# A selective-scan stage with its two channel halves side by side: one B and one C broadcast for both, and the decay factors in SBUF

**Trace summary.** One profiled execution on the slowest core, in us unless ns is written; L12 is line 12 of the kernel. 1 busy time (PEld: TensorE's weight loads), 2 busy tenths in 40 slices (PEclk: granted clock), 3 DMA queues, 4 the chain that ended last, 5 costly groups with the idle time before them and its releaser, 6 DMA issues.

```text
span 5049.8 us, 65093 instructions
## 1 busy us (share of the span) xinstructions
PE 4282.3 (85%) x23930; PEld 2053.2 (41%) x23930; DVE 2846.6 (56%) x6761; ACT 2696.0 (53%) x4906; POOL 1208.6 (24%) x1940
## 2 busy tenths in 40 slices
PE   7888768999898889999876778888887998968989
PEld 4212335655421236555541234545543334323333
DVE  3888445655478856664335973544445652356622
ACT  4488643555458764554446544565554673326642
POOL 1100113333210023332023651111122003430024
PEclk8799876898779988998877997899986998969989
DMA  1100102111010011110000000000000100000000
GB/s 47 25 15 14 43 1 64 35 35 33 22 40 16 12 55 35 33 33 16 6 10 0 0 8 8 8 15 8 15 28 23 24 10 0 28 20 21 14 1 9
DMA packets 48030, 104.22 MB, mean 21 GB/s; under 512 B 15064, under 2 KB 15064, under 8 KB 46432
## 3 DMA queue, kind: packets, MB, share of 16 engines
q1 hardware_dynamic: 47712, 100.06, 7.3%
HBM read 40.24 MB, written 1.05 MB: 8 GB/s over the span
## 4 chain that ended last, share of the span: by engine, by line
PE 60%; DVE 19%; ACT 13%; POOL 3%; issue 2%; SPq 1%; DMA 0%; POOLq 0%; DVEq 0%; ACTq 0%
PE PS L446 29%; PE PS L984 8%; PE PS L931 6%; DVE SM L1058 6%; DVE AR L2275 3%; PE PS L963 2%; ACT AR L453 2%; ACT TP L492 2%; PE PS L2455 2%; DVE AR L450 2%; POOL SV L522 2%; PE PS L1622 1%; SPq L915 1%; PE PS L1612 1%; PE PS L1667 1%
## 5 line engine op out<-in xcount | busy, mean ns | idle before, releaser
L1058 DVE TENSOR_REDUCE SM<-PS 128x1 f32<-128x512 f32 (+3 forms) x1792 | 1029.3, 627 | 248.9 <-PE PS L931 157.3
L446 PE MATMUL PS<-AR,WS 128*128 128x512 f32 (+1 forms) x2112 | 1079.8, 651 | 83.6 <-DVE AR L450 30.9
L1032 ACT ACTIVATE AR<-PS 128x1024 f32<-128x1024 f32 (+3 forms) x896 | 825.9, 934 | 327.6 <-PE PS L966 161.6
L453 ACT ACTIVATE AR<-PS 128x512 f32<-128x512 f32 (+8 forms) x777 | 456.5, 596 | 563.3 <-PE PS L446 348.4
L931 PE MATMUL PS<-AR 51*128 51x512 bf16 (+3 forms) x1792 | 523.8, 388 | 163.5 <-DVE SM L1058 99.6
L446 PEld LDWEIGHTS PS<-AR,WS 128*128 128x128 f32 (+1 forms) x2112 | 398.4, 202 | 527.9 <-issue 397.1
L1690 ACT ACTIVATE AR<-PS,SM 128x128 f32<-128x128 f32 x512 | 230.4, 455 | 451.1 <-DVE SM L1756 448.4
L984 PE MATMUL PS<-AR 128*32 128x512 f32 (+3 forms) x3584 | 442.7, 566 | 1.3 <-ACT AR L1032 0.9
L931 PEld LDWEIGHTS PS<-AR 51*128 51x128 bf16 x1792 | 129.5, 94 | 676.6 <-DVE SM L1058 476.9
L963 PE MATMUL PS<-AR 51*128 51x512 bf16 (+3 forms) x1792 | 383.8, 364 | 11.8 <-ACT AR L1032 11.0
L1091 POOL CAST MBT<-SM 128x8 bf16<-128x8 f32 x128 | 28.2, 220 | 1260.2 <-DVE SM L1062 1058.2
(11 more groups left out here) (307 smaller groups left out, 7458.7 us busy)
## 6 DMA issues: line engine op xcount, KB each, us to landing
TP<-RAW SPq DMA_DIRECT2D x512, 64.0 KB, 2.0
AR<-AR SPq DMA_DIRECT2D x768, 32.0 KB
WS<-wall SPq DMA_DIRECT2D x4, 3654.5 KB, 11.1
WS<-wall SPq DMA_DIRECT2D x8, 902.5 KB, 4.5
WS<-wall SPq DMA_DIRECT2D x2, 3334.5 KB, 10.8
WS<-wall SPq DMA_DIRECT2D x1, 2384.0 KB, 8.1
WS<-wall SPq DMA_DIRECT2D x1, 1543.5 KB, 6.2
AR<-pad SPq DMA_DIRECT2D x88, 12.0 KB
```

The costliest lines, as they stand in the source:

```text
L446: t = e.matmul(o, l, r, start=(n == 0), stop=(n == len(pairs) - 1))
L453: return e.activation(o, i, ACT.Copy, scale=1.0)
L1032: e.activation(pv[:, :, off:512], sv[:, :, off:512], ACT.Exp, scale=scale).then_inc(*F.at_exp.up((s, u, p2)))
L1058: e.tensor_reduce(mh[:, at, k0 // 512:k0 // 512 + 1], bank(ring(n + g), m), AX.X, ALU.max, negate=True).then_inc(*F.at_max.up((s, k, i, rr ...
```

**Timings so far.**

- median of 3 runs: 5051.58 us (5050.32 to 5051.8)
- the profiled execution's time, and its span: 5051.58 us, 5049.8 us
- busy in the whole span: PE, DVE, ACT, POOL: 85%, 56%, 53%, 24%
- the scan loop: first scan starts, last addition to MU ends: 2740.2 us, 2983.9 us
- in 2850 to 2960 us of it, busy: PE, DVE, ACT, POOL: 82.4, 100.3, 60.5, 67.2 of 110 us
- TensorE's granted clock in that stretch: 0.94

**Task.**

```python
    dA = jnp.exp(jnp.einsum('bld,dn->bldn', delta, A))          # (2, 1024, 256, 16)
    dBu = jnp.einsum('bld,bln,bld->bldn', delta, Bm, u)
    def step(hst, inp):
        dA_t, dBu_t, C_t = inp
        hst = dA_t * hst + dBu_t
        y = jnp.einsum('bdn,bn->bd', hst, C_t)
        return (hst, y)
    _, ys = lax.scan(step, h0, (dA..., dBu..., Cm...))
    y = ys.transpose(1, 0, 2) + u * D
    y = y * jax.nn.silu(z)
    return y @ out_proj_w
```

**Change tried.** The loop runs over sequence and state, with both halves inside. B and C of a state are broadcast once, and one copy of B in SBUF serves both halves (32 broadcasts and copies of each kind instead of 64). `DA` becomes two buffers, one for each half, in SBUF (in `TP`) instead of one in PSUM. `MY` is two sums in PSUM, one for each half, and VectorE adds both to `MU` at the end of a sequence. The scans, the products, the identity matmuls and the exponentials are as many and as large as before. TensorE's order in one state is: B, the sum of the last state's half 0, C, the sum of the last state's half 1; B of the next sequence's first state comes behind the last sums of the sequence.

```diff
--- before.py
+++ after.py
@@ -2097,13 +2097,12 @@
         MA = SM[:, 128:160]
         DTB = big(1)[0:8, :]
         SOFT = [(slot(3), slot(4), slot(5)), (slot(6), slot(7), AR[:, 24576:25088])]
-        DA = PS[:, 2048:3072]
+        DA = [TP[:, 0:1024], TP[:, 1024:2048]]
         DB = [TP[:, 2048:3072], TP[:, 3072:4096], AR[:, 23552:24576], AR[:, 24576:25600]]
         HS = [big(4)[:, 0:1024], big(4)[:, 1024:2048]]
         BS = [big(1)[:, 0:1024], big(1)[:, 1024:2048]]
         PB_, PC_ = PS[:, 0:1024], PS[:, 1024:2048]
-        MY = PS[:, 3072:4096]
-        STEPS = [(b, d, j) for b in range(2) for d in range(2) for j in range(16)]
+        MY = PS[:, 2048:4096].rearrange("p (d t) -> p d t", d=2)
 
         def l2m_pe(e, w, s, W):
             n, h, y = big(0), big(1), big(1)
@@ -2137,35 +2136,39 @@
                     free[k] = F.ssm_relu.on((s, c, d))
             w.wait_ge(*F.ssm_bc_low.on((s, 3)))
             w.wait_ge(*F.ssm_bc_mid.on((s, 3)))
-            for k in range(-2, len(STEPS) + 1):
-                if 0 <= k < len(STEPS):
-                    b, d, j = STEPS[k]
+            for b in range(2):
+                late = []
+
+                def summed(j, d):
+                    w.wait_ge(*F.ssm_hc.on((s, b, j, d)))
+                    if j == 0:
+                        w.wait_ge(*free[4 + 2 * d])
+                        w.wait_ge(*free[5 + 2 * d])
+                    for o in range(2):
+                        t = e.matmul(MY[:, d, cs(o)], C("I"), DB[(2 * j + d) % 4][:, cs(o)], start=(j == 0), stop=(j == 15))
+                    t.then_inc(*F.ssm_y.up((s, b, j, d)))
+                    if j == 15:
+                        free[4 + 2 * d] = free[5 + 2 * d] = F.ssm_y_added.on((s, b, d))
+
+                for j in range(16):
+                    w.wait_ge(*free[0])
+                    w.wait_ge(*free[1])
+                    for o in range(2):
+                        t = mm(e, PB_[:, cs(o)], (H["J32"][:, j:j + 1].to_broadcast([96, 128]), BC[0:96, 1024 * b + 512 * o:1024 * b + 512 * o + 512]))
+                    t.then_inc(*F.ssm_b.up((s, b, j)))
+                    free[0] = free[1] = F.ssm_b_copied.on((s, b, j))
+                    if j:
+                        summed(j - 1, 0)
                     w.wait_ge(*free[2])
                     w.wait_ge(*free[3])
                     for o in range(2):
                         t = mm(e, PC_[:, cs(o)], (H["J32"][:, 16 + j:17 + j].to_broadcast([96, 128]), BC[0:96, 1024 * b + 512 * o:1024 * b + 512 * o + 512]))
-                    t.then_inc(*F.ssm_c.up((s, k)))
-                    free[2] = free[3] = F.ssm_hc.on((s, k))
-                if k + 2 < len(STEPS):
-                    b, d, j = STEPS[k + 2]
-                    w.wait_ge(*free[0])
-                    w.wait_ge(*free[1])
-                    for o in range(2):
-                        t = mm(e, PB_[:, cs(o)], (H["J32"][:, j:j + 1].to_broadcast([96, 128]), BC[0:96, 1024 * b + 512 * o:1024 * b + 512 * o + 512]))
-                    t.then_inc(*F.ssm_b.up((s, k + 2)))
-                    free[0] = free[1] = F.ssm_b_copied.on((s, k + 2))
-                if k >= 1:
-                    b, d, j = STEPS[k - 1]
-                    w.wait_ge(*F.ssm_hc.on((s, k - 1)))
-                    if j == 0:
-                        w.wait_ge(*free[6])
-                        w.wait_ge(*free[7])
-                    for o in range(2):
-                        t = e.matmul(MY[:, cs(o)], C("I"), DB[(k - 1) % 4][:, cs(o)], start=(j == 0), stop=(j == 15))
-                    t.then_inc(*F.ssm_y.up((s, k - 1)))
-                    if j == 15:
-                        free[6] = free[7] = F.ssm_y_added.on((s, b, d))
-            free[4] = free[5] = F.ssm_scan.on((s, len(STEPS) - 1))
+                    t.then_inc(*F.ssm_c.up((s, b, j)))
+                    free[2] = free[3] = F.ssm_hc.on((s, b, j, 1))
+                    if j:
+                        summed(j - 1, 1)
+                summed(15, 0)
+                summed(15, 1)
             for c in ALL:
                 w.wait_ge(*F.ssm_gated.on((s, c)))
                 w.wait_ge(*F.ssm_gated_pool.on((s, c)))
@@ -2219,18 +2222,18 @@
                     e.activation(r1, r2, ACT.Ln, bias=1.0).then_inc(*F.ssm_log.up((s, c, d)))
             w.wait_ge(*F.ssm_a_negated.on(s))
             w.wait_ge(*F.ssm_softplus.on((s, 3, 1)))
-            for k in range(-2, len(STEPS)):
-                if k >= 0:
-                    b, d, j = STEPS[k]
-                    if k >= 1:
-                        w.wait_ge(*F.ssm_scan.on((s, k - 1)))
-                    e.activation(DA, MD[:, d, 1024 * b:1024 * b + 1024], ACT.Exp,
-                                 scale=MA[:, 16 * d + j:16 * d + j + 1]).then_inc(*F.ssm_da.up((s, k)))
-                if k + 2 < len(STEPS):
-                    if k >= 0:
-                        w.wait_ge(*F.ssm_bu.on((s, k)))
-                    w.wait_ge(*F.ssm_b.on((s, k + 2)))
-                    copy(e, BS[k % 2], PB_).then_inc(*F.ssm_b_copied.up((s, k + 2)))
+            for b in range(2):
+                for j in range(16):
+                    k = 16 * b + j
+                    if k >= 2:
+                        w.wait_ge(*F.ssm_bu.on((s, (k - 2) // 16, (k - 2) % 16, 1)))
+                    w.wait_ge(*F.ssm_b.on((s, b, j)))
+                    copy(e, BS[j % 2], PB_).then_inc(*F.ssm_b_copied.up((s, b, j)))
+                    for d in range(2):
+                        if k >= 1:
+                            w.wait_ge(*F.ssm_scan.on((s, (k - 1) // 16, (k - 1) % 16, d)))
+                        e.activation(DA[d], MD[:, d, 1024 * b:1024 * b + 1024], ACT.Exp,
+                                     scale=MA[:, 16 * d + j:16 * d + j + 1]).then_inc(*F.ssm_da.up((s, b, j, d)))
             for c in ALL:
                 w.wait_ge(*F.ssm_out.on((s, c)))
                 copy(e, y[:, cs(c)], bank(c)).then_inc(*F.ssm_out_copied.up((s, c)))
@@ -2268,18 +2271,21 @@
             for d in range(2):
                 w.wait_ge(*F.ssm_du.on((s, d)))
                 e.tensor_scalar(MU[:, d, :], MU[:, d, :], W("D")[:, d:d + 1], None, ALU.mult).then_inc(*F.ssm_ud.up((s, d)))
-            for k, (b, d, j) in enumerate(STEPS):
-                t_, db, hs = slice(1024 * b, 1024 * b + 1024), DB[k % 4], HS[k % 2]
-                w.wait_ge(*F.ssm_da.on((s, k)))
-                w.wait_ge(*F.ssm_bu.on((s, k)))
-                e.tensor_tensor_scan(hs, DA, db, 0.0, ALU.mult, ALU.add).then_inc(*F.ssm_scan.up((s, k)))
-                w.wait_ge(*F.ssm_scan.on((s, k)))
-                w.wait_ge(*F.ssm_c.on((s, k)))
-                e.tensor_tensor(db, hs, PC_, ALU.mult).then_inc(*F.ssm_hc.up((s, k)))
-                if j == 15:
-                    w.wait_ge(*F.ssm_y.on((s, k)))
+            for b in range(2):
+                t_ = slice(1024 * b, 1024 * b + 1024)
+                for j in range(16):
+                    for d in range(2):
+                        db = DB[(2 * j + d) % 4]
+                        w.wait_ge(*F.ssm_da.on((s, b, j, d)))
+                        w.wait_ge(*F.ssm_bu.on((s, b, j, d)))
+                        e.tensor_tensor_scan(HS[d], DA[d], db, 0.0, ALU.mult, ALU.add).then_inc(*F.ssm_scan.up((s, b, j, d)))
+                        w.wait_ge(*F.ssm_scan.on((s, b, j, d)))
+                        w.wait_ge(*F.ssm_c.on((s, b, j)))
+                        e.tensor_tensor(db, HS[d], PC_, ALU.mult).then_inc(*F.ssm_hc.up((s, b, j, d)))
+                for d in range(2):
+                    w.wait_ge(*F.ssm_y.on((s, b, 15, d)))
                     w.wait_ge(*F.ssm_ud.on((s, d)))
-                    e.tensor_tensor(MU[:, d, t_], MY, MU[:, d, t_], ALU.add).then_inc(*F.ssm_y_added.up((s, b, d)))
+                    e.tensor_tensor(MU[:, d, t_], MY[:, d, :], MU[:, d, t_], ALU.add).then_inc(*F.ssm_y_added.up((s, b, d)))
             for c in ALL:
                 w.wait_ge(*F.ssm_y_added.on((s, c // 2, 0)))
                 e.tensor_tensor(MZ[:, 0, cs(c)], MZ[:, 0, cs(c)], MU[:, 0, cs(c)], ALU.mult).then_inc(*F.ssm_gated.up((s, c)))
@@ -2298,12 +2304,16 @@
             for d in range(2):
                 w.wait_ge(*F.ssm_softplus.on((s, 3, 1)))
                 e.tensor_tensor(DU[:, d, :], MD[:, d, :], MU[:, d, :], ALU.mult).then_inc(*F.ssm_du.up((s, d)))
-            for k, (b, d, j) in enumerate(STEPS):
-                w.wait_ge(*F.ssm_du.on((s, d)))
-                w.wait_ge(*F.ssm_b_copied.on((s, k)))
-                if k >= 4:
-                    w.wait_ge(*F.ssm_y.on((s, k - 4)))
-                e.tensor_tensor(DB[k % 4], DU[:, d, 1024 * b:1024 * b + 1024], BS[k % 2], ALU.mult).then_inc(*F.ssm_bu.up((s, k)))
+            for b in range(2):
+                for j in range(16):
+                    k = 32 * b + 2 * j
+                    for d in range(2):
+                        w.wait_ge(*F.ssm_du.on((s, d)))
+                        w.wait_ge(*F.ssm_b_copied.on((s, b, j)))
+                        if k + d >= 4:
```

(3 more changed lines are left out.)

**Effect.** The edit cost 1.3% of the run time.

| | before | after |
|---|---|---|
| median | 5051.69 us | 5119.98 us (5116.99 to 5120.85) |
| ratio to before, 95% interval | | 1.0134 [1.0116, 1.0152] |
| profiled execution's time, its span | 5051.58, 5049.8 us | 5115.79, 5114.0 us |
| scan loop, first scan to end of the last addition | 243.7 us | 312.0 us (2736.70 to 3048.72) |
| TensorE's granted clock in the loop | 0.94 | 0.81 |

What follows compares the result with a forecast made beforehand. VectorE's scans and GpSimd's products, taking turns, were to bound the loop: 64 steps about 280 us, plus about 10 us for middle and end, 290 - 244 = +46 us, giving 5098 us, between 5083 and 5118 us.

Steps and rivals of the forecast that it cites:

- The gain that was expected beside it: Scan loop: waits for TensorE and ScalarE shrink from about 17 us to about 5 us, alone -12 us.
- fewer meeting points with TensorE: Scan loop: two instead of four; before, the four additions waited 10.6 us for TensorE.
- two buffers for the exponential: Scan loop: meant to shrink the scans' waits for ScalarE's exponential, 5.2 us before.
- one new bubble in the middle: Middle of the scan loop: first broadcast of the second half stands behind the first's last sum, 3 us of new waiting.
- The price of a round: Scan loop step: scan and GpSimd product take turns, 2.29 + 2.35 = 4.64 us, less some 0.2 us hidden, about 4.45 us.
- that every round is full: Scan loop: with two GpSimd products done ahead, 64 steps of about 4.45 us make about 280 us.
- about 10 us for the middle (where the sequences meet) and the end: Scan loop: TensorE's sum, broadcast, copy and first product in the middle, plus the end, add about 10 us.
- "a little": TensorE: a lower clock, as its load falls, could add a little time; no size given.

**Why the kernel became slower, and where the prediction was right and wrong.**

**The main cause.** The exponential's outcome was moved from PSUM to SBUF. That made the scan an instruction with both inputs in SBUF, and in these traces such a VectorE instruction and a GpSimd product with its inputs in SBUF run one after the other. A scan of 2.29 us and a product of 2.35 us, which used to overlap, became a round of 4.30 us, against 3.48 us from scan to scan before. The move alone, made in the kernel before, took the loop from 243.7 to 292.6 us and the time from 5048.2 to 5098.8 us. With both halves merged but the decay kept in PSUM (the two halves' sums put into one) the loop took 233.1 us. So the place of the decay, and not the new order of the halves, is the main cause of the slower kernel. The prediction named it, from the profile before: in another stage, the linear recurrence, a product of 1.26 us took 3.15 us beside a scan with two SBUF inputs. The Trainium skill (SBUF — State Buffer, SBUF: two separate sides) calls it an exclusive lock that whoever starts first holds for the whole instruction; the traces agree, since a scan that started 0.20 us behind a product took 4.29 us instead of 2.29.

**The gain that was expected beside it: right in size, one reason not needed.** The prediction gave the merge -12 us: fewer meeting points with TensorE, two buffers for the exponential, one new bubble in the middle. The run with the merge and no change of place had a loop 10.6 us shorter. It had a single buffer for the exponential, and no scan waited for ScalarE all the same, against 5.2 us before; so the second buffer isn't needed for that. The new bubble was 1.7 us, where 3 us was forecast. The whole time of this run, 0.9988 of before with an interval to 1.0001, can't tell the gain from none.

**The price of a round: slightly too high.** The prediction took 4.45 us, two durations less 0.2 us that a handover hides. It was 4.30 us wherever both engines had work, so 0.34 us is hidden. 64 x 4.30 = 275 us.

**The step that failed: that every round is full, with GpSimd's next product always ready in time.** The prediction put no wait for GpSimd into its rounds, gave about 10 us for the middle (where the sequences meet) and the end, and came to a loop of 290 us and a time of 5098 us, at most 5118 us. The loop took 312.0 us and the kernel 5119.98 us. With B broadcast one state (two rounds, one for each half) ahead, and nothing else changed, the loop took 282.5 us and the kernel 5089.66 us, so 29.5 us of loop came from the late broadcast. The price of a round was put too high by 0.15 us, about 10 us over 64 rounds, which hid part of this error: that the time came out only 2 us beyond the range is luck.

The changed order makes B late in this way. Ahead of B of the next state, TensorE's program has the broadcast of C for the present state and the last sum of the state before; both wait for VectorE's last product of the state before. So the broadcast can't leave until VectorE is already in the present state. At 3.48 us a step that was early enough: the run with the merge and the decay in PSUM has the same order, and its scans waited for GpSimd once, 1.7 us. When scan and product take turns, a late copy is dearer. From the scan of 2755.47 us to that of 2783.89 us in the changed kernel six rounds took 28.4 us instead of 25.8, and the trace shows two ways of losing time:

- At 2769.39 us GpSimd started a product, after 3.12 us of waiting for its copy and 0.20 us ahead of a scan whose own input had long been ready. The scan took 4.29 us, as it stood behind that whole product.
- At 2780.85 us it started the first of two products, after 4.82 us of waiting. The next scan needs that product and waited 0.99 us openly. By then the second product had started, 0.14 us ahead of the scan, and the scan took 4.35 us.

Over the loop the scans waited 15.5 us openly for GpSimd, and the rest lies inside longer scans: 64 scans of 3.34 us instead of the 3.13 us of a plain round are 13 us. 15.5 + 13 = 28.5 us, next to the 29.5 that the earlier broadcast gave back.

**The parts add up.** The move alone is +48.9 us of loop, the merge -10.6, together +38.3; the changed kernel with the early broadcast is +38.8. The late broadcast's 29.5 us makes it 68.3.

**TensorE's clock: not needed for the loss, its own share open.** The granted clock fell from 0.94 to 0.81 in the loop, so TensorE was at the lower of its two levels (1.2 instead of 2.4 GHz) for part of it, and some groups of four identity matmuls took 3.25 to 3.62 us instead of 1.88. The prediction allowed for "a little" from this. Two stretches of the changed kernel, each from the first scan of a state to the start of GpSimd's next product, with the four identity matmuls in each (the third number from the end of a row is the granted clock):

```profile
2765.30:2769.40 4.10, 2.76 (x8) 1.07 (x8) 4.07 (x3) 1.12 (x3) 0.98 (x2) 1.00 0.00 0
2775.06:2780.85 5.79, 5.65 (x11) 2.39 (x12) 5.76 (x4) 1.11 (x3) 0.97 (x2) 0.71 0.00 0
```

```profile
2765.88 1.88 PE L2148 MATMUL PS<-TP,CS 128*128 128x512 f32 x4
...
2775.91 3.30 PE L2148 MATMUL PS<-AR,CS 128*128 128x512 f32 x4
```

In the first the granted clock was 1.00, and the state still took 9.76 us (2765.30 to 2775.06) instead of two rounds of 4.30; in the second it was 0.71, the product came later, and the state took 8.83 us (to 2783.89), though the next scan then took 4.35 us. So a broadcast in this place costs time at the full clock too. With the early broadcast the clock was 0.87 and the rounds were 4.30 us. How much of the 29.5 us the clock added or took away over the whole loop no run separates.

**What to carry to other kernels.**

Before an operand moves between PSUM and SBUF, count for each VectorE instruction how many of its inputs are in SBUF, and look at what GpSimd does at that time. The second SBUF input turned two overlapping instructions into consecutive ones, worth 49 us here, more than four times what the merge saved. Once two engines take turns, the sum of both is the bound, and what feeds either of them has to be ready before its turn; here the broadcast issued one state (two rounds) earlier gave back 29.5 us. Check in the new order, step by step, what stands ahead of each producer in its engine's program, since slack that was enough for the overlapping engines wasn't enough for these.

**What the runs showed of the hardware.**

A turn is handed over at no cost that shows: 2.29 + 2.35 us alone made 4.30 us, with 0.34 us of start and end hidden. A scan with both inputs in SBUF isn't slower by itself (2.28 us with GpSimd idle at its start). A scan that depends on a product can lose its turn to the next product on GpSimd's queue, as that one starts first. In the changed kernel the product that the scan of 2783.89 us needs, and the one that starts 0.14 us ahead of this scan (4.35 us):

```profile
2780.85 2.94 POOL L2316 TENSOR_TENSOR AR<-AR 128x1024 f32<-128x1024 f32 x1 [4.82 <-ACT AR L453]
...
2783.75 2.34 POOL L2316 TENSOR_TENSOR AR<-AR 128x1024 f32<-128x1024 f32 x1
```

And a duration in the trace holds this waiting: in the run with the early broadcast GpSimd looks busy for 272.6 of 282.5 us with products that take 2.35 us each when nothing is in their way.
